# Four 64x64 products per group in the second chunk's first tile

### What is the reference?

```python
inputs = x0                       # (512 batches, 32 fields, 32 dims), f32
x, res = inputs, []
for W in (W0, W1):                # (32*32, 128), (32*128, 128)
    prev = x.shape[1]
    z = jnp.einsum('bhd,bmd->bhmd', inputs, x).reshape(b, 32 * prev, 32)
    x = jnp.einsum('bpd,pj->bjd', z, W)
    res.append(x)
out = jnp.sum(jnp.concatenate(res, axis=1), axis=-1)   # (512, 256)
```

### What does the change do?

t1 of the second chunk (`SQUARES = (1,)`) is made of four 64x64 matmuls per group. The host now lays the batches out so that the two row halves of a group (two batches each) go to columns of different banks, and since `xb` is block-diagonal, 64 rows need only 64 moving columns. Row half 0 writes one bank, row half 1 another; each matmul takes 64 of the 128 pairs. Both banks are announced together at the end (`t1_done` by 2), and ScalarE copies them by `copy_t1_row`. t1 has four banks, there is one accumulator bank, the staged products cycle through six banks, and the natural products through seven, starting with t1's. Because of the new order of batches, the first chunk's t1 and all of t2 and te write their columns as two runs per matmul.

```diff
+ROW_B = QUAD_B // 2
+SQUARES = (1,)
...
-        t1_ps = [ctx.enter_context(nc.psum_tensor(f"t1_ps{k}", [P, 512], F32)) for k in range(3)]
+        t1_ps = [ctx.enter_context(nc.psum_tensor(f"t1_ps{k}", [P, 512], F32)) for k in range(4)]
...
-        acc_ps = [ctx.enter_context(nc.psum_tensor(f"acc_ps{c}", [P, 512], F32)) for c in range(CHUNKS)]
-        staged_ps = [te_ps] + t1_ps + t2_ps + [acc_ps[1]]
-        natural_ps = [acc_ps[1], t1_ps[1], t2_ps[0], t1_ps[2], t1_ps[0], t2_ps[1], te_ps]
+        acc_ps = ctx.enter_context(nc.psum_tensor("acc_ps", [P, 512], F32))
+        staged_ps = [te_ps] + t1_ps + t2_ps
+        natural_ps = [t1_ps[0], t1_ps[1], t2_ps[0], t1_ps[2], t1_ps[3], t2_ps[1], te_ps]
...
+            def copy_t1_row(o, row):
+                bank = 2 * o + row
+                at = (o % CHUNK_OCTS) * QUAD_B + row * ROW_B
+                act.wait_ge(t1_done, 2 * o + 2)
+                target = t1[:, :, :].rearrange("p h (c b) -> p c h b", c=2)[:, :, :, at:at + ROW_B]
+                act.activation(target, t1_ps[bank % 4][:, :].rearrange("p (c b h) -> p c h b", c=2, h=FIELDS),
                                ACT.Copy).then_inc(t1_copied, 1)
...
-                copy_t1(o, 0)
-                copy_t1(o, 1)
+                for n in range(2):
+                    if c in SQUARES:
+                        copy_t1_row(o, n)
+                    else:
+                        copy_t1_side(o, n)
...
+            def first_tile_bank(bank):
+                if bank >= 4:
+                    pe.wait_ge(t1_copied, bank - 3)
+                else:
+                    staged_out(t1_ps[bank])
+                return t1_ps[bank % 4]
+
+            def first_tile(o):
+                for side in range(2):
+                    bank = first_tile_bank(2 * o + side)
+                    for i in range(QUAD):
+                        g = side * QUAD + i
+                        last = pe.matmul(bank[:, :].rearrange("p (q i n) -> p q i n", q=2, i=QUAD)[:, :, i, :], z1[o % 2][:, g, :],
+                                         xb[o % RING][:, :, g, :], start=True, stop=True)
+                    last.then_inc(t1_done, 1)
+
+            def first_tile_squares(o):
+                banks = [first_tile_bank(2 * o + row) for row in range(2)]
+                for g in range(OCT):
+                    for row in range(2):
+                        rows = slice(row * 64, row * 64 + 64)
+                        batches = xb[o % RING][rows, 2 * row:2 * row + 2, g, :]
+                        for col in range(2):
+                            pairs = slice(col * 64, col * 64 + 64)
+                            last = pe.matmul(banks[row][pairs, g * 64:(g + 1) * 64], z1[o % 2][rows, g, pairs], batches,
+                                             start=True, stop=True, tile_position=(row * 64, col * 64))
+                last.then_inc(t1_done, 2)
...
                 for g in range(OCT):
-                    cols = slice(g * 64, (g + 1) * 64)
-                    pe.matmul(t2_ps[r][0:64, cols], z2[r][:, g, 0:64], xb[rb][:, :, g, HALF:FIELDS],
+                    side, i = divmod(g, QUAD)
+                    batches = t2_ps[r][:, :].rearrange("p (c q i n) -> p c q i n", c=2, q=2, i=QUAD)[:, side, :, i, :]
+                    pe.matmul(batches[0:64], z2[r][:, g, 0:64], xb[rb][:, :, g, HALF:FIELDS],
                               start=True, stop=True, tile_position=(0, 0))
...
-                        last = pe.matmul(te_ps[side * 64:side * 64 + X_COLS, i * P:(i + 1) * P], xe[r][:, g, :],
+                        batches = te_ps[side * 64:side * 64 + X_COLS, :].rearrange("p (q i n) -> p q i n", q=2, i=QUAD)
+                        last = pe.matmul(batches[:, :, i, :], xe[r][:, g, :],
                                          xb[rb][:, :, g, :], start=True, stop=True, tile_position=(0, side * 64))
...
-    x = np.asarray(r_inputs).reshape(CHUNKS, 2, CHUNK_OCTS, QUAD, GROUP_B, FIELDS, DIMS)
-    by_dim = x.transpose(4, 6, 0, 2, 1, 3, 5).reshape(P, OCTS * OCT, FIELDS)
+    x = np.asarray(r_inputs).reshape(CHUNKS, 2, CHUNK_OCTS, 2, QUAD, 2, FIELDS, DIMS)
+    by_dim = x.transpose(3, 5, 7, 0, 2, 1, 4, 6).reshape(P, OCTS * OCT, FIELDS)
```

More of the change, by code:

```diff
@@ L43, with late_kernel @@
 HJ = FIELDS * J
-def defer_kernel(nc, x_dims, w0_turned, w0_rows, w1, out):
+ROW_B = QUAD_B // 2
+SQUARES = (1,)
+def late_kernel(nc, x_dims, w0_turned, w0_rows, w1, out):
     with ExitStack() as ctx:
@@ L483, in copy_x, with copy_t1_side @@
                 act.activation(xe[o % 2][:, :, 0:FIELDS], x[:, o * OCT:(o + 1) * OCT, :], ACT.Copy).then_inc(xe_copied, 1)
-            def copy_t1(o, side):
+            def copy_t1_side(o, side):
                 quad = 2 * o + side
@@ L490, in copy_t1 @@
                     act.wait_ge(near_stored, 16 * NEAR_STORES)
-                act.activation(t1[:, :, at:at + QUAD_B], t1_ps[quad % 3][:, :].rearrange("p (b h) -> p h b", h=FIELDS),
+                act.activation(t1[:, :, at:at + QUAD_B], t1_ps[quad % 4][:, :].rearrange("p (b h) -> p h b", h=FIELDS),
+                               ACT.Copy).then_inc(t1_copied, 1)
+            def copy_t1_row(o, row):
[4 more added lines that the diff above has]
+                act.activation(target, t1_ps[bank % 4][:, :].rearrange("p (c b h) -> p c h b", c=2, h=FIELDS),
                                ACT.Copy).then_inc(t1_copied, 1)
@@ L512, in copy_acc @@
                     act.wait_ge(out_stored, 32 * c)
-                act.activation(out_sb[:, :, :].rearrange("p k b -> p (k b)"), acc_ps[c][:, :], ACT.Copy).then_inc(acc_copied, 1)
+                act.activation(out_sb[:, :, :].rearrange("p k b -> p (k b)"), acc_ps[:, :], ACT.Copy).then_inc(acc_copied, 1)
             for i in range(STAGED):
@@ L554, in bank_emptied @@
             def bank_emptied(bank):
-                for k in range(3):
+                for k in range(4):
                     if bank is t1_ps[k]:
-                        pe.wait_ge(t1_copied, max(q for q in range(2 * CHUNK_OCTS) if q % 3 == k) + 1)
+                        pe.wait_ge(t1_copied, max(q for q in range(2 * CHUNK_OCTS) if q % 4 == k) + 1)
                 for k in range(2):
@@ L562, in bank_emptied @@
                     pe.wait_ge(te_copied, CHUNK_OCTS)
-                if bank is acc_ps[1]:
-                    staged_out(bank)
             def staged_out(bank):
@@ L573, in warm_up @@
                 for n in range(WARM):
-                    pe.matmul(acc_ps[0][:, 0:CHUNK_B], zeros[:, 0:P], zeros[:, 0:CHUNK_B], start=True, stop=True)
+                    pe.matmul(acc_ps[:, 0:CHUNK_B], zeros[:, 0:P], zeros[:, 0:CHUNK_B], start=True, stop=True)
             def near_products():
@@ L625, in cubes @@
                 pe.wait_ge(z1_made, Z1_OPS * (o + 1))
[L626 to L636, removed]
+                if o // CHUNK_OCTS in SQUARES:
+                    first_tile_squares(o)
+                else:
+                    first_tile(o)
                 pe.wait_ge(z2_made, o + 1)
@@ L642, in cubes @@
                 for g in range(OCT):
-                    cols = slice(g * 64, (g + 1) * 64)
-                    pe.matmul(t2_ps[r][0:64, cols], z2[r][:, g, 0:64], xb[rb][:, :, g, HALF:FIELDS],
+                    side, i = divmod(g, QUAD)
+                    batches = t2_ps[r][:, :].rearrange("p (c q i n) -> p c q i n", c=2, q=2, i=QUAD)[:, side, :, i, :]
+                    pe.matmul(batches[0:64], z2[r][:, g, 0:64], xb[rb][:, :, g, HALF:FIELDS],
                               start=True, stop=True, tile_position=(0, 0))
-                    last = pe.matmul(t2_ps[r][64:128, cols], z2[r][:, g, 64:128], xb[rb][:, :, g, 0:HALF],
+                    last = pe.matmul(batches[64:128], z2[r][:, g, 64:128], xb[rb][:, :, g, 0:HALF],
                                      start=True, stop=True, tile_position=(0, 64))
@@ L664, in output @@
                 pe.wait_ge(t2_copied, CHUNK_OCTS * (c + 1))
-                cube, square = acc_ps[c][:, 0:CHUNK_B], acc_ps[c][:, CHUNK_B:2 * CHUNK_B]
+                cube, square = acc_ps[:, 0:CHUNK_B], acc_ps[:, CHUNK_B:2 * CHUNK_B]
                 for h in range(FIELDS):
@@ L719 @@
     out = nc.dram_tensor("out", (2 * J, BATCH), F32, kind="ExternalOutput").ap()
-    defer_kernel(nc, *args, out)
+    late_kernel(nc, *args, out)
     result = run_bass_kernel_spmd(nc, [arrays], core_ids=[0])
```

### Where does the old version spend its time?

One profiled execution on the slowest core, in us unless ns is written; L12 is line 12 of the kernel. 1 busy time (PEld: TensorE's weight loads), 2 busy tenths in 40 slices (PEclk: granted clock), 3 DMA queues, 4 the chain that ended last, 5 costly groups with the idle time before them and its releaser, 6 DMA issues.

```text
span 157.4 us, 3234 instructions
## 1 busy us (share of the span) xinstructions
PE 152.8 (97%) x1372; PEld 120.7 (77%) x1372; DVE 64.3 (41%) x125; ACT 60.9 (39%) x109; POOL 36.3 (23%) x77
## 2 busy tenths in 40 slices
PE   6999999999999999999999999999999999999991
PEld 5643444899999995338888889999999988888880
DVE  0827600077777704999970000677777000000000
ACT  3176787666666663010000001776666640000001
POOL 8993000044444444000000000354410000000000
PEclk9999999999999999999999999999999999999999
DMA  4999999789999769998190000031100038628001
GB/s 151 352 332 337 286 229 328 219 321 329 293 294 360 250 199 317 328 428 244 37 363 28 4 0 0 6 107 33 38 30 0 4 58 196 137 83 329 0 0 67
DMA packets 17422, 28.00 MB, mean 178 GB/s; under 512 B 1984, under 2 KB 10432, under 8 KB 16960
## 3 DMA queue, kind: packets, MB, share of 16 engines
q1 hardware_dynamic: 15360, 25.69, 51.4%
q0 software_dynamic: 2048, 2.10, 4.9%
HBM read 17.30 MB, written 10.49 MB: 177 GB/s over the span
## 4 chain that ended last, share of the span: by engine, by line
PE 97%; ACT 0%; POOL 0%; issue 0%; POOLq 0%
PE t_ps L634 20%; PE acc_ps L669 18%; PE t_ps L644 10%; PE te_ps L658 9%; PE acc_ps L673 9%; PE acc_ps L683 4%; PE t_ps L598 3%; PE t_ps L606 3%; PE acc_ps L574 3%; PE t_ps L612 3%; PE t_ps L581 3%; PE t_ps L617 2%; PE acc_ps L680 2%; PE acc_ps L612 1%; PE t_ps L589 1%; PE te_ps L581 1%
## 5 line engine op out<-in xcount | busy, mean ns | idle before, releaser
L333 POOL DMA_DIRECT2D xb<-x_dims x64 | 31.8, 504 | 77.7 <-PE te_ps L658 77.5
L634 PE MATMUL t_ps<-xb,z 128*128 128x128 f32 x256 | 32.6, 281 | 0.0
L491 ACT ACTIVATE t<-t_ps 128x512 f32<-128x512 f32 x32 | 19.1, 598 | 34.3 <-PE t_ps L634 34.2
L634 PEld LDWEIGHTS t_ps<-xb,z 128*128 128x128 f32 x256 | 29.9, 192 | 3.1 <-issue 3.1
L669 PE MATMUL acc_ps<-t,v 128*128 128x256 f32 x128 | 28.2, 381 | 0.0
L400 DVE TENSOR_TENSOR z<-x 128x384 f32<-128x384 f32 x16 | 8.9, 558 | 46.4 <-PE t_ps L646 42.7
L669 PEld LDWEIGHTS acc_ps<-t,v 128*128 128x128 f32 x128 | 24.2, 190 | 4.2 <-issue 1.0
L413 DVE TENSOR_TENSOR z<-x 128x1024 f32<-128x1024 f32 x16 | 19.5, 1217 | 0.0
L644 PE MATMUL t_ps<-xb,z 128*64 128x64 f32 x256 | 18.3, 225 | 0.0
L646 PE MATMUL t_ps<-xb,z 128*64 128x64 f32 x256 | 18.3, 225 | 0.0
L644 PEld LDWEIGHTS t_ps<-xb,z 128*64 128x64 f32 x256 | 16.1, 138 | 1.9
(11 more groups left out here) (72 smaller groups left out, 129.6 us busy)
## 6 DMA issues: line engine op xcount, KB each, us to landing
d_te<-te SPq DMA_DIRECT2D x4, 768.0 KB, 10.4
w_sb<-w SPq DMA_DIRECT2D x8, 256.0 KB, 5.1
xb<-x_dims POOLq DMA_DIRECT2D x64, 32.0 KB, 4.7
x<-x_dims SPq DMA_DIRECT2D x4, 512.0 KB, 8.2
v<-d_row SPq DMA_DIRECT2D x1, 2048.0 KB, 9.4
gram<-d_te SPq DMA_DIRECT2D x2, 1024.0 KB, 5.8
d_row<-te SPq DMA_DIRECT2D x4, 256.0 KB, 3.3
d_flip<-te SPq DMA_DIRECT2D x4, 256.0 KB, 3.2
```

Source lines behind the costliest of these rows:

```text
L333: pool.dma_start(xb[r][rows, b, :, :].rearrange("p g f -> p (g f)"), x_dims[rows, cols])\
L491: act.activation(t1[:, :, at:at + QUAD_B], t1_ps[quad % 3][:, :].rearrange("p (b h) -> p h b", h=FIELDS), ACT.Copy).then_inc(t1_copied, 1)
L634: last = pe.matmul(t1_ps[quad % 3][:, i * P:(i + 1) * P], z1[r][:, g, :], xb[rb][:, :, g, :], start=True, stop=True)
```

### What were the times without the change?

| | us |
|---|---|
| median of the runs | 159.23 |
| the profiled execution | 159.42 |
| its span, first to last instruction | 157.4 |
| TensorE busy | 152.8 |
| weight loads (beside the matmuls) | 120.7 |
| VectorE busy | 64.3 |
| ScalarE busy | 60.9 |
| GpSimd busy | 36.3 |

### Did it help?

The kernel now needs 3.3% less time.

The changed kernel takes 154.25 us (median of four, 153.71 to 155.06) against 159.28 before: a ratio of 0.967, with an interval of 0.962 to 0.972; the medians are 5.0 us apart. The profiled execution took 154.76 us, its span 152.7.

A forecast was written before the change was run, and what follows sets the result against it. TensorE was taken to bound the kernel, busy 152.8 of 157.4 us. Squares take off 6.8 us, other parts nothing: 159.42 - 6.8 = 152.6, by the median 152.4; range 151.8 to 159.0 at 0.82.

The forecast's parts named there:

- the likeliest case: Second-chunk t1: four squares run abreast on TensorE; kernel 152.4 us (151.8 to 154.0), chance 0.66.
- C's floor per record: Second-chunk t1: each record takes at least about 22 ns, gain only 3.2 us, kernel 156.0; chance 0.08.
- B: Second-chunk t1: row halves share one weight path and load in turn; 0.28 us gained, about 159.0; chance 0.08.
- the form of C that had 0.03: Second-chunk octets: TensorE's supply of records limited at between 27 and 35 ns each, still faster than before; chance 0.03.
- Part 1: Second-chunk t1 in squares: stage 1.10 us for 1.98 (octet 8: 1.78), 6.8 us off TensorE.
- D: Second-chunk t1: row halves run one after the other; 0.5 us lost, 159.7; chance 0.05.
- Part 2: First-chunk t1, t2 and te writing two runs per matmul: zero forecast, at most 1.5 us over 512 rounds.
- Parts 3 to 7: ScalarE's copies, VectorE, xb loads, banks and the kernel's end: all stay covered behind TensorE, no cost in the forecast.
- The sum: Whole kernel: 159.42 - 6.8 = 152.6 us profiled, 0.19 less by the median, 152.4.
- rival C: Second-chunk octets: supply of records limits TensorE, up to 182 us; chance 0.03 between 27 and 35 ns, 0.10 above.
- C's two limits: Supply time per record in second-chunk octets: below 27 ns changes nothing, from 35 ns the kernel is slower than before.
- Even from first to last: Sign cited against a high supply limit: t2's rounds are even, with no sign of a supply running dry.

The follow-up runs named there:

- the row split: Changed kernel with second-chunk t1 as two products of 64 rows and all 128 weight columns per group: 160.03 us against 159.92 for the kernel before, 0.999.
- the layout alone: Changed kernel without its squares, keeping new batch order, two-run outputs and banks: 159.75 us against 159.96 for the kernel before the change, 0.999.

### Why was the prediction right, and where it missed?

The direction, the mechanism of the gain and the range (151.8 to 159.0) held. 154.25 lies just above the likeliest case's own range, which ended at 154.0. That it still lies in the whole range is in part luck: the range went up to 159.0 for C's floor per record and for B, and neither came; what cost the time is the form of C that had 0.03.

- *Part 1, the squares.* Right: a stage of 1.09 for 1.10, octets of 3.05 for 3.05, four records a round. Rivals B and D fell with the row split and with this stage. The floor for each record fell too: 64 records in 1.09 are 17 ns each, switch included. The Trainium skill's floor of about 25 ns (TensorE: Matmul & The Clock Gate, Part 1) does not hold for neighbours on different tiles, nor for their average: the measurement decides.
- *Part 2, the two-run outputs.* Right at zero, shown by the layout alone.
- *Parts 3 to 7.* No engine became late; VectorE kept 0.21 us or more per dense octet in hand, and the end is as long as before.
- *The sum.* Wrong by a quarter: 6.8 forecast, 5.0 between the medians, 5.4 in the octets of the profile. The term that failed is the supply of records, which the sum put at nothing: rival C was set aside as an alternative with 0.13 where it was a part of the outcome. The supply is one block in 3.78 us, 30 ns for a record. That lies between C's two limits (27 and 35 ns), and I gave that interval 0.03. "Even from first to last" was no evidence, since a block of 256 lasted two octets of 128 then, 7.9 us. And it is not a rate from the first record on: four octets run on the lead, so the loss is about 1.5 us and not 8 x 0.3.

The Trainium skill (Runtime: NRT & Kernel Launch, Instruction fetch mechanics) has a rule that I left out: instructions arrive in blocks of 256, the next one fetched while the current one runs, and this is mostly hidden because dispatch is slower than the fetch. The trace agrees with the blocks (256 instructions from stop to stop). It disagrees with the hiding: t1 of squares goes through 128 instructions in 1.09 us, 8.5 ns each, faster than the 14.8 at which blocks come.

### What carries over to other kernels?

Splitting small f32 products into four 64x64 tiles nearly halves their time here, because it halves the weight load together with the stream. The stream halves only because `xb` is block-diagonal: each row half needs 64 of the 128 moving columns. The split also multiplies the instructions: count TensorE's instructions per microsecond, and where a stretch of several hundred runs faster than blocks arrive (here 256 in 3.8 us, with DMA nearly idle), put plain or long products between dense ones. Many dense octets in a row do not pay in the first chunk, where DMA is 0.9 busy: with that chunk in squares too the kernel went from 0.967 of the time before to 1.021. A single dense octet there (0 or 7) kept its gain.

### What did the runs show of the hardware that was not expected?

- TensorE can run out of instructions in straight-line code: stops of 0.3 to 0.5 us in the changed kernel with DMA at 0.13, up to 3.6 us with DMA at 0.91, each a whole multiple of 256 instructions from the others of its trace.
- During stops of 3.63 and 2.98 us the granted clock fell to its lower level, and t1 of squares took 1.92 in place of 1.09.
- Products of 64 rows and 128 columns, two abreast, took 1.93 where eight products of 128 rows take 1.98: with the stream halved, the load of 128 columns alone keeps the round as long.
